# First attention of a two-block transformer: score, slot-weight and value products on 32-column diagonal tiles

**Trace summary.** How to read it: one execution, slowest core, us unless ns; L and a number is a source line. 1 busy time by engine, 2 the same in 40 slices (tenths; PEclk the granted TensorE clock), 3 DMA queues, 4 the chain that set the end, 5 groups by cost and what they waited for, 6 DMA issues and landing times. The chain is left out here.

```text
span 1531.8 us, 34473 instructions
## 1 busy us (share of the span) xinstructions
PE 1401.6 (92%) x13782; PEld 1112.2 (73%) x13782; DVE 981.2 (64%) x1953; ACT 507.0 (33%) x1123; POOL 513.5 (34%) x544
## 2 busy tenths in 40 slices
PE   2999999999999999999998488999999779997996
PEld 2688888888888888888886366777777666775664
DVE  2777777777777777777776346434332435665886
ACT  2333333433334333333333322223232222222442
POOL 0644444444544444544442221213131211213111
PEclk9999999999999999999999789999999889997999
DMA  6000000000000000000000340000000360000620
GB/s 196 7 12 12 12 12 12 28 12 12 12 11 26 12 11 12 5 1 2 1 1 1 112 135 0 1 1 0 0 0 0 99 182 1 0 0 2 178 75 25
DMA packets 33223, 46.81 MB, mean 31 GB/s; under 512 B 6447, under 2 KB 22153, under 8 KB 32585
## 3 DMA queue, kind: packets, MB, share of 16 engines
q1 hardware_dynamic: 30904, 42.73, 9.2%
q10 hardware_dynamic: 2112, 2.10, 0.5%
q0 software_dynamic: 80, 0.26, 0.1%
HBM read 42.71 MB, written 2.36 MB: 29 GB/s over the span
## 5 line engine op out<-in xcount | busy, mean ns | idle before, releaser
L231 POOL TENSOR_TENSOR rstd<-mse,mhalf 128x4 f32<-128x4 f32 x64 | 65.1, 1017 | 283.3 <-DVE mse L641 283.3
L553 ACT ACTIVATE ex<-ok,mn 128x64 f32<-128x64 f32 x256 | 68.2, 337 | 221.5 <-DVE mn L672 221.5
L398 PE MATMUL AW<-w_o,ogT_s 128*128 128x256 f32 x512 | 129.1, 395 | 0.7 <-ACT ogT_s L478 0.7
L815 POOL TENSOR_TENSOR hT_lo<-h,hT_hi 128x512 fp32r<-128x512 f32 x44 | 56.8, 1291 | 192.9 <-ACT hT_hi L988 192.9
L226 POOL TENSOR_TENSOR turned<-t1c,t2s 128x512 f32<-128x512 f32 x62 | 79.6, 1283 | 118.5 <-DVE t2s L601 118.5
L1051 DVE SCALAR_TENSOR_TENSOR t<-th,m 128x512 f32<-128x512 f32 (+1 forms) x56 | 38.4, 686 | 121.3 <-ACT th L993 93.5
L612 DVE RECIPROCAL enz<-SC 128x128 f32<-128x128 f32 x128 | 112.6, 922 | 4.7 <-PE SC L352 4.7
L301 PE MATMUL PJ<-hs_hi,w_hi 128*128 128x512 f32 x248 | 115.2, 465 | 0.0
L312 PE MATMUL PJ<-w_hi,hs_hi 128*128 128x512 f32 x256 | 111.8, 437 | 0.0
L616 DVE SCALAR_TENSOR_TENSOR gs<-gs,PJ 128x512 f32<-128x512 f32 x64 | 44.0, 687 | 101.7 <-ACT gs L494 101.7
L398 PEld LDWEIGHTS AW<-w_o,ogT_s 128*128 128x128 f32 x512 | 93.1, 192 | 17.1 <-ACT ogT_s L478 1.1
(11 more groups left out here) (388 smaller groups left out, 3709.5 us busy)
## 6 DMA issues: line engine op xcount, KB each, us to landing
we_ring<-in_we SPq DMA_DIRECT2D x64, 256.0 KB, 3.1
w_raw<-in_w_slices SPq DMA_DIRECT2D x48, 128.0 KB, 2.1
turned<-in_w_slices ACTq DMA_DIRECT2D x4, 512.0 KB, 7.3
xres<-in_x SPq DMA_DIRECT2D x2, 1024.0 KB, 14.3
out_rows<-xres SPq DMA_DIRECT2D x16, 128.0 KB, 1.7
w1r<-in_w1i SPq DMA_DIRECT2D x1, 1408.0 KB, 6.6
w_s<-in_w SPq DMA_DIRECT2D x2, 682.0 KB
w_o<-in_wo SPq DMA_DIRECT2D x1, 1024.0 KB, 5.6
```

The source lines that it names most:

```text
L231: pool.tensor_tensor(rstd[:, :], mse[:, :], mhalf[:, :], ALU.pow).then_inc(o_rstd, 1)
L398: m = pe.matmul(AW[:, 2 * P:2 * P + D], ogT_s[:, h * P:(h + 1) * P], w_o[:, i // G % 2, h, :], start=(h == 0), stop=(h == HQ - 1))
L553: act.activation(ex[:, cols], ok[:, cols], ACT.Exp, scale=-1.0, bias=mn[:, h:h + 1]).then_inc(ok_exp, 1)
L815: eng.tensor_tensor(hT[1][s, m % 2, :], h[s, m % 2, :], hT[0][s, m % 2, :].bitcast(F32), ALU.subtract).then_inc(second, 1)
```

**Old kernel.**

- time, median of 3: 1534.99 us (1533.26 to 1536.98)
- profiled execution: 1533.58 us
- its span in the trace: 1531.8 us
- TensorE matmul busy: 1401.6 us (92%)
- VectorE busy: 981.2 us (64%)
- ScalarE, GpSimd busy: 507.0, 513.5 us
- granted TensorE clock, mean: 0.97
- first attention, matmuls of L383: 59.8 to 841.8 us

**Computes.**

```python
x = x + attn(cond(x))                      # cond: one 32x32 matrix for each sequence
q, k = rope(hs @ Wq.T), rope(hs @ Wk.T);  v = hs @ Wv.T
s = clip(hs @ Ws1.T @ Ws2.T + bs2, -32, 32)
es, enz = exp(s), exp(-cumlogsumexp(s, tokens))
A  = where(mask, q @ k.T * DK**-0.5, 0)    # t x j, causal within a sequence
ok = enz * (A @ es)
qv = softmax(ok)
W2 = where(mask, (qv * enz) @ es.T, 0)     # t x j, the same mask
o  = W2 @ v
y  = (rmsnorm(o) * silu(hs @ Wg.T)) @ Wo.T
```

**Patch.** Scores and slot weights are computed for the diagonal blocks only: for each pair of heads, sequence and head of the pair one matmul with 32 columns of weights and 32 of moving data, written to the sequence's 32 partitions (`tile_position=(e * 64, b * 32)`). The two PSUM banks become two halves of one tensor, so that VectorE masks all 4 heads of 32 columns in one operation, with masks of 128 x 32. The two masked products have tiles of their own, `am` and `wm`. The values become 16 matmuls with 32 rows and 32 columns of weights instead of 4 with 128 x 128. One more small mask is loaded.

```diff
-        mA = sb("mA", [P, P])
+        mA = sb("mA", [P, T])
+        m01_own = sb("m01_own", [P, T])
...
-        masked = sb("masked", [P, QW])
+        am = sb("am", [P, HQ, T])
+        wm = sb("wm", [P, HQ, T])
...
-        TA = psum("TA", [P, QW])
+        pair = psum("AW_TA", [P, 2, QW])
+        AW, TA = pair[:, 0, :], pair[:, 1, :]
...
+        both = pair[:, :, 0:2 * T].rearrange("p e (a t) -> p a e t", a=2)
+        def by_pairs(ap):
+            return ap[:, :, :].rearrange("p (a e) t -> p a e t", a=2)
+        def for_heads(mask):
+            return mask[:, :].unsqueeze(1).unsqueeze(1).to_broadcast([P, 2, 2, T])
...
 scores:
                     for s in range(2):
-                        for e in range(2):
-                            rows = slice(e * M0, (e + 1) * M0)
-                            m = pe.matmul([AW, TA][e][:, a * P:(a + 1) * P], turned[rows, q % 2, 1, a, s, toks],
-                                          turned[rows, q % 2, 0, a, s, toks], start=(s == 0), stop=(s == 1))
+                        for b in range(BPG):
+                            own = slice(toks.start + b * T, toks.start + (b + 1) * T)
+                            for e in range(2):
+                                rows = slice(e * M0, (e + 1) * M0)
+                                m = pe.matmul(pair[b * T:(b + 1) * T, e, a * T:(a + 1) * T], turned[rows, q % 2, 1, a, s, own],
+                                              turned[rows, q % 2, 0, a, s, own], start=(s == 0), stop=(s == 1),
+                                              tile_position=(e * M0, b * T))
...
 slot_scores:
-                        m = pe.matmul(OE[toks, h * M0:(h + 1) * M0], masked[toks, h * P + b * T:h * P + (b + 1) * T],
+                        m = pe.matmul(OE[toks, h * M0:(h + 1) * M0], am[toks, h, :],
...
 slot_weights:
-                for h in range(HQ):
-                    rows, col = slice(h % 2 * M0, (h % 2 + 1) * M0), slice(h // 2 * P, (h // 2 + 1) * P)
-                    m = pe.matmul([AW, TA][h % 2][:, col], esT_s[rows, col], pT_s[rows, col], start=True, stop=True)
+                for a in range(2):
+                    for b in range(BPG):
+                        own = slice(a * P + b * T, a * P + (b + 1) * T)
+                        for e in range(2):
+                            rows = slice(e * M0, (e + 1) * M0)
+                            m = pe.matmul(pair[b * T:(b + 1) * T, e, a * T:(a + 1) * T], esT_s[rows, own], pT_s[rows, own],
+                                          start=True, stop=True, tile_position=(e * M0, b * T))
...
 values:
-                    m = pe.matmul(OO[:, h * P:(h + 1) * P], masked[:, h * P:(h + 1) * P], v_s[:, i % 2, h * P:(h + 1) * P],
-                                  start=True, stop=True)
+                    for b in range(BPG):
+                        toks = slice(b * T, (b + 1) * T)
+                        m = pe.matmul(OO[toks, h * P:(h + 1) * P], wm[toks, h, :], v_s[toks, i % 2, h * P:(h + 1) * P],
+                                      start=True, stop=True, tile_position=(b * T, b * T))
...
 vector, after the scores:
-                dve.wait_ge(o_mm, i)
-                for odd, bank in enumerate((AW, TA)):
-                    m = dve.tensor_tensor(pairs(masked[:, :])[:, :, odd, :], evens(bank), twice(mA), ALU.mult)
-                m.then_inc(a_mask, 1)
+                dve.wait_ge(ok_mm, i)
+                dve.tensor_tensor(by_pairs(am), both, for_heads(mA), ALU.mult).then_inc(a_mask, 1)
...
 vector, after the slot weights:
-                for odd, bank in enumerate((AW, TA)):
-                    m = dve.tensor_tensor(pairs(masked[:, :])[:, :, odd, :], evens(bank), twice(m01), ALU.mult)
-                m.then_inc(w2_mask, 1)
+                dve.wait_ge(o_mm, i)
+                dve.tensor_tensor(by_pairs(wm), both, for_heads(m01_own), ALU.mult).then_inc(w2_mask, 1)
```

More of the change, by code:

```diff
@@ L36, with attention0 @@
 RMS_EPS = 1e-5
-def attention0(nc, k, xres, x, cond, wcond, w_slices, wo, ws1, ws2b, ucol, gnorm, rope_cos, rope_sin, maskA, mask01):
+def attention0(nc, k, xres, x, cond, wcond, w_slices, wo, ws1, ws2b, ucol, gnorm, rope_cos, rope_sin, maskA, mask01, mask01_own):
     with ExitStack() as ctx:
@@ L98, in attention0 @@
         PJ = [psum(f"PJ{i}", [P, QW]) for i in range(2)]
-        TA = psum("TA", [P, QW])
+        pair = psum("AW_TA", [P, 2, QW])
+        AW, TA = pair[:, 0, :], pair[:, 1, :]
         TB = psum("TB", [P, QW])
-        AW = psum("AW", [P, QW])
         SC = psum("SC", [P, QW])
@@ L108, in attention0 @@
         s2_raw = [t2c[0:RW, :], t2s[0:RW, :]]
-        products = [(t1c, t1s, t2c, t2s), (masked, og, sq, ogT_s)]
+        products = [(t1c[:, :], t1s[:, :], t2c[:, :], t2s[:, :]), (gs[:, 1, :], og[:, :], sq[:, :], ogT_s[:, :])]
         scratch = nc.dram_tensor("chosen_rows", (B, TW), F32, kind="Internal").ap()
@@ L169, in attention0 @@
         block = ctx.enter_context(nc.Block())
-        LOADS = 6
+        LOADS = 7
         @block.sync
@@ L189, in _ @@
             sp.dma_start(u_col[:, :], ucol).then_inc(ld, 16)
-            for to, of in ((cosb, rope_cos), (sinb, rope_sin), (mA, maskA), (m01, mask01), (gn_col, gnorm)):
+            for to, of in ((cosb, rope_cos), (sinb, rope_sin), (mA, maskA), (m01, mask01), (m01_own, mask01_own),
+                            (gn_col, gnorm)):
                 sp.dma_start(to[:, :], of).then_inc(ld, 16)
@@ L1966, in build @@
         mlp1(nc, k, xres, out, last)
-ATT0 = "x cond wcond w_slices wo ws1 ws2b ucol gnorm rope_cos rope_sin mask_scale mask01".split()
+ATT0 = "x cond wcond w_slices wo ws1 ws2b ucol gnorm rope_cos rope_sin mask_scale mask01 mask01_own".split()
 MLP0 = "ada0 wg wu wd ag au ad bg bu bd w1 w3 w2".split()
@@ L2033, in constants @@
     seen = ((j // T == t // T) & (j <= t)).astype(np.float32)
+    own = np.tile(seen[0:T, 0:T], (BPG, 1))
     inv0 = 1.0 / np.float32(10000.0) ** (np.arange(0, DK, 2, dtype=np.float32) / DK)
@@ L2042, in constants @@
         "rope_cos": np.cos(turn0), "rope_sin": np.sin(turn0),
-        "mask_scale": seen * np.float32(DK ** -0.5), "mask01": seen,
+        "mask_scale": own * np.float32(DK ** -0.5), "mask01": seen, "mask01_own": own,
         "cneg": np.tile(later, (BPG, 1)), "rcos1": cos1, "rsin1": sin1,
```

**Estimate beforehand.** The prediction took TensorE to bound the first attention. Scores and slot weights save 0.38 + 0.24 = 0.62 us a step, 40 us over 64 steps; with 6 us for instruction supply, 1535 - 40 + 6 = 1501 us, range 1486 to 1529.

**After the run.** New time over old: 0.9723, so faster.

The changed kernel takes 1493.44 us (median of 4, 1490.16 to 1494.37) against 1534.97 us before: ratio 0.9723, 95% interval 0.9711 to 0.9735, so 41.5 us less. The profiled execution took 1494.37 us, its span is 1492.5 us, its mean granted TensorE clock 0.968 (0.970 before).

The account below looks back on a forecast made before the run.

Parts of the forecast that it names:

- What bounds the kernel: First attention: TensorE's stages follow without a gap in a step of about 12.5 us; VectorE is busy 9.7 us.
- The scores: First attention, TensorE: 64 short passes instead of 16 wide ones, at 10 to 11 ns each, 0.70 us instead of 1.08.
- The slot weights: First attention, TensorE: 32 short passes instead of 8, 0.36 to 0.42 us instead of 0.63.
- The values: First attention, TensorE: stay at 1.0 us, as four tiles share the array but each streams the same 128 columns.
- The masks: First attention, VectorE: one operation of 128 columns, about 0.29 us instead of 0.83; smaller masks alone win nothing.
- The instruction supply: TensorE's issue in the first attention: about double the instructions per step, so 6 us deducted from the gain.
- The strongest case against it: First attention, TensorE: a supply gap of 1.7 us every step would cost 109 us against 40 won, giving 1604 us.

**Why the prediction was right, and where three of its terms were not.**

The change took 41.5 us off 1535 us. The cause is the scores' and the slot weights' own time on TensorE, which is what the first attention is bound by: from the start of the stage to the start of the next, scores fell from 1.08 to 0.68 us and slot weights from 0.63 to 0.28 in each of 64 steps. With these two products alone in small tiles, and the old wide masks and values, the kernel took 1485.9 us, 49.2 us less than before. The tiled values give back 8 of these: alone, they made the kernel 8.1 us slower.

- **What bounds the kernel.** The prediction said TensorE, stage behind stage, so that a stage's saving is the step's saving. That held: the step fell from 12.46 to 11.80 us, and no other engine took over. With scores alone in small tiles the gain was 22.5 us, with the slot weights too 49.2 us.
- **The scores.** It took 10 to 11 ns for a pass of 32 columns from the second attention's scores, which are also 32 columns wide and spread over many places of the array, and not the 18 to 20 ns of the slot scores with 64 columns on four places. So 0.70 us; measured 0.68, 10.6 ns a pass on average. The choice of the row was the step that mattered: at 18 ns nothing would have been won.
- **The slot weights.** It put them at 0.36 to 0.42 us; measured 0.28, 8.8 ns a pass, so the mechanism was right and the saving 0.1 us a step too small. The price was the mean of 113 passes in a row. In the scores' 64 the first 32 start within 0.17 us, then none starts for 0.07 us, and the rest of the stage takes 0.45 us, in every step; the slot weights are 32 passes and do not reach that pause. What makes the pause was not tested.
- **The values.** It said that they stay at 1.0 us because four tiles side by side stream four times as many passes of the same 128 columns. The stage did stay, 1.01 us. The step missed the wait in front: TensorE's weight loads stood 0.35 us on issue before the first tiled pass, and the projection ahead of it grew from 1.46 to 1.55 us from start to start, the values from 0.99 to 1.01. That is 0.11 us a step, 7 us in all, which the prediction did not have.
- **The masks.** It said that smaller masks win nothing by themselves. With the wide masks kept (0.83 us where the change has 0.28) and the small products in, the slot scores started as soon as in the change after the same 1.71 us of TensorE's work, and VectorE still waited 0.17 us for them. They are slack, though not much of it is left: over 64 steps TensorE's weight loads were idle 20.9 us ahead of the slot scores, 18.8 in the change.
- **The instruction supply.** It took 6 us off the gain for gaps in the supply. No such cost came on top of the stages: the first attention lost 41.6 us, all of what they say, with 12759 passes where there had been 6711. The pause of 0.07 us in the scores may be one of supply, but it lies within their 0.68 us. The rest of the program, which the change leaves alone, took 1.5 us more in the profiled execution.

So 1501 us came out 8 us too high. The deduction for supply that did not come stood by chance where the cost of the tiled values belonged (6 us for 7), and the slot weights were undersold by 64 x 0.1 us. The strongest case against it, a supply gap of 1.7 us in every step, did not occur in any step of the first attention.

What makes the pass so short is that neighbouring passes fall on different places, the parts of the array (64 rows by 32 columns) that the small tiles take. With the same 64 passes of the scores, but 8 in a row on one place, the stage took 1.44 us, 22.5 ns a pass, and the kernel, with the slot weights' passes grouped by place too, 1541 us, no faster than before the change. With 8 in a row and no sum between them it was again 1.44 us; with 4 in a row and the sum right behind it 0.77 us. So it is the run on one place that counts, and the change's loop order, which moves on after each matmul's two passes, is part of its gain. Each place also writes its own 32 partitions of one PSUM bank, and no run parts the two.

**What to carry to other kernels.**

Tile a product onto the diagonal when both its stationary and its moving side shrink with the blocks (128 to 32 columns each for scores and slot weights: 1.08 to 0.68 us, 0.63 to 0.28); where the moving side stays (values, 128 columns), the passes multiply as fast as the places do, and only the wait in front of the tiled passes is left, 8 us here (0.35 us ahead of each stage, most of it hidden behind the matmuls still running). Make the place of the array the innermost loop. And price a small pass from a row that has the same columns and about as many places in turn, from the start of its stage to the start of the next.

**What the runs showed of the hardware.**

- Passes of 32 columns came 8.8 to 10.6 ns apart when the places took turns, 22.5 ns apart with 8 in a row on one place, and 10.6 to 12.0 ns with 4 (a stage's time from start to start, over its passes). Within the 64 passes of the scores the first 32 started within 0.17 us, about 5 ns apart, and a pause of 0.07 us followed. The Trainium skill, TensorE: Matmul & The Clock Gate, in the section on the 56 ns gap, gives about 25 ns as the least from start to start however few the columns; here that is near the pace of a single place alone, and with places in turn the measurement is well below it and decides.
- TensorE's weight loads stood 0.35 us on issue ahead of tiled values behind an untiled projection, and 0.09 to 0.10 us of it was new from start to start. Ahead of slot weights on 64 rows they stood as long with 8 passes as with 32 (22.5 us in 63 steps).
- Nearly twice the passes of TensorE in the first attention brought no more idle time of its matmuls: 9.1 us (12759 passes in 740.4 us, 731.4 busy), and 9.2 us before (6711 in 782.0, 772.9 busy).
